# Cross attention with values ahead of keys, the context's transposes ahead of those of the probabilities, and the low part of the context last on VectorE

## What was changed

It reorders four instruction lists of a step. TensorE makes the values before the keys, and transposes the context of batch b+2 before the probabilities of batch b, not after them. ScalarE follows: values out, keys out, high part of the context, then the transposed probabilities. VectorE makes the low part of the context of batch b+2 at the end of step b, where it made it for batch b+1 after the maxima of step b; the low part of batch 1 is made once ahead of the steps. GpSimd's one wait before it overwrites the tiles of the context is now on the keys, which come last.

```diff
-            pool.wait_ge(s["v_ps"], B)
+            pool.wait_ge(s["k_ps"], B)
...
@@ ScalarE, step
                 if last:
                     load_table(ACT.Sqrt)
                 else:
+                    values(b + 1, 1 - par)
                     keys(b + 1)
-                    values(b + 1, 1 - par)
+                    if ctx:
+                        ctx_hi(b + 2)
                 probs_t(b)
-                if ctx and not last:
-                    ctx_hi(b + 2)
...
@@ VectorE, step
-            def step(b, par, first=False, second=False, last=False):
+            def step(b, par, first=False, second=False, last=False, ctx=True):
 
                 maxima(b)
-                if not last:
-                    ctx_lo(b + 1)
                 if not first:
                     take(b - 1, second)
                 normalise(b, par)
                 if not last:
                     last_key(b + 1)
                     probs_t(b)
+                    if ctx:
+                        ctx_lo(b + 2)
...
+            ctx_lo(1)
             dve.wait_ge(s["headsel_ready"], 1)
             step(0, 0, first=True)
...
-            step(B - 2, 0)
+            step(B - 2, 0, ctx=False)
...
@@ TensorE, step
                 else:
+                    values(b + 1)
                     keys(b + 1)
-                    values(b + 1)
+                    if ctx:
+                        pe.wait_ge(s["v_ready"], b + 2)
+                        ctx_t(par, pair)
                 probs_t(b, first)
-                if ctx and not last:
-                    pe.wait_ge(s["v_ready"], b + 2)
-                    ctx_t(par, pair)
```

## The computation

```python
def _L0_xattn_ref(x_q, x_kv, wq, bq, wk, bk, wv, bv, wo, bo):
    q = _split_heads(x_q @ wq.T + bq)
    k = _split_heads(x_kv @ wk.T + bk)
    v = _split_heads(x_kv @ wv.T + bv)
    scores = jnp.einsum('bhqd,bhkd->bhqk', q, k) * scale
    attn = jax.nn.softmax(scores, axis=-1)
    out = jnp.einsum('bhqk,bhkd->bhqd', attn, v)
    ...
    return out @ wo.T + bo
x = x + _L0_xattn_ref(_layernorm(x, axis=-1), ctx_1024, ...)
```

## Baseline

| what | value |
|---|---|
| time, median of 3 runs | 672.45 us (672.03 to 674.12) |
| time of the profiled execution | 673.26 us |
| its span | 671.5 us |
| busy over the span: TensorE, VectorE, ScalarE, GpSimd | 92%, 74%, 51%, 54% |
| busy in 160 to 180 us (20 us) | TensorE 17.86, VectorE 15.87, ScalarE 12.85, GpSimd 7.22 us |
| busy in 220 to 240 us (20 us) | TensorE 17.30, VectorE 17.13, ScalarE 12.35, GpSimd 11.65 us |
| granted TensorE clock in both stretches | 1.00 |

### One profiled run, no edit

One profiled execution on the slowest core, in us unless ns is written; L12 is line 12 of the kernel. 1 busy time (PEld: TensorE's weight loads), 2 busy tenths in 40 slices (PEclk: granted clock), 3 DMA queues, 4 the chain that ended last, 5 costly groups with the idle time before them and its releaser, 6 DMA issues.

```text
span 671.5 us, 13327 instructions
## 1 busy us (share of the span) xinstructions
PE 620.8 (92%) x4260; PEld 522.9 (78%) x4260; DVE 499.4 (74%) x931; ACT 345.5 (51%) x780; POOL 365.4 (54%) x393
## 2 busy tenths in 40 slices
PE   5998998999898889789999988999999999999997
PEld 4877877877777778678888877878888888888885
DVE  6578777877878898897777787747477777777773
ACT  4666666666666663253344356366444444444441
POOL 3444233433446583336666568027777777777950
PEclk9899999999999999989999999879999999999999
DMA  6221112112121100200000001001795555555501
GB/s 209 104 69 50 55 47 62 53 41 68 49 55 47 45 10 1 79 0 1 1 1 0 1 17 40 9 1 47 164 208 142 142 144 143 140 144 141 132 1 62
DMA packets 37820, 45.77 MB, mean 68 GB/s; under 512 B 6218, under 2 KB 29348, under 8 KB 37668
## 3 DMA queue, kind: packets, MB, share of 16 engines
q1 hardware_dynamic: 37796, 45.46, 25.7%
HBM read 44.14 MB, written 1.31 MB: 68 GB/s over the span
## 4 chain that ended last, share of the span: by engine, by line
PE 72%; DVE 16%; issue 7%; ACT 3%; DVEq 1%; DMA 1%
PE ps L1220 20%; PE ps L1221 18%; PE ps L1222 18%; PE ps L1315 4%; PE ps L1288 3%; DVE cT_lo L858 3%; PE ps L1257 2%; ACT sc L684 2%; PE ps L1436 2%; PE ps L1446 1%; DVE nmax L866 1%; DVE rsin L975 1%; DVE probs L881 1%; DVE rcos L970 1%; DVE oT_lo L1011 1%
## 5 line engine op out<-in xcount | busy, mean ns | idle before, releaser
L1150 DVE TENSOR_TENSOR h_lo<-hid,h_hi 128x512 fp32r<-128x512 f32 x80 | 72.5, 945 | 62.4 <-ACT h_hi L776 62.4
L495 POOL TENSOR_TENSOR w_hi<-w_raw,ones 128x256 fp32r<-128x256 f32 x80 | 76.4, 954 | 72.4 <-PE ps L1222 72.4
L776 ACT ACTIVATE h_hi<-hid 128x512 fp32r<-128x512 f32 x80 | 46.3, 624 | 80.9 <-PE ps L1222 78.6
L497 POOL TENSOR_TENSOR w_lo<-w_raw,w_hi 128x256 fp32r<-128x256 f32 x80 | 83.7, 1046 | 6.2
L390 POOL TENSOR_TENSOR qd<-q,halfmask 128x256 f32<-128x256 f32 x32 | 23.4, 731 | 115.3 <-PE ps L1288 95.5
L1166 DVE TENSOR_TENSOR hid<-hid,cwb 128x512 f32<-128x512 f32 x64 | 71.9, 1161 | 0.8 <-ACT hid L766 0.6
L766 ACT ACTIVATE hid<-ps,hbias 128x512 f32<-128x512 f32 x80 | 55.1, 689 | 33.5 <-PE ps L1222 30.8
L1220 PE MATMUL ps<-xT_hi,w_hi 128*128 128x512 f32 x160 | 64.0, 400 | 3.9 <-ACT sc L684 3.1
L599 ACT ACTIVATE probs<-ps,nmax 128x257 f32<-128x257 f32 x128 | 59.1, 474 | 15.5 <-DVE nmax L866 15.5
L483 POOL TENSOR_TENSOR rot<-rcos,rbias 128x512 f32<-128x512 f32 x28 | 36.0, 1287 | 54.4 <-DVE rcos L970 54.4
L1221 PE MATMUL ps<-xT_lo,w_hi 128*128 128x512 f32 x160 | 63.9, 400 | 0.0
(11 more groups left out here) (214 smaller groups left out, 1745.6 us busy)
## 6 DMA issues: line engine op xcount, KB each, us to landing
cwb<-cw_scratch SPq DMA_DIRECT2D x64, 256.0 KB, 3.9
c_raw<-in_ctx SPq DMA_DIRECT2D x32, 256.0 KB, 2.6
w_raw<-in_L_ffn_w SPq DMA_DIRECT2D x64, 128.0 KB, 3.5
wraw<-in_L_attn_qkv_w SPq DMA_DIRECT2D x24, 128.0 KB, 2.1
w_raw<-in_L_ffn_sw SPq DMA_DIRECT2D x16, 128.0 KB, 2.5
resid<-in_x SPq DMA_DIRECT2D x2, 512.0 KB, 4.1
w_raw<-in_L_attn_qkv_b SPq DMA_DIRECT2D x1, 1024.0 KB, 5.0
wraw<-in_L_attn_out_w SPq DMA_DIRECT2D x8, 128.0 KB, 2.0
```

The source lines that it names most:

```text
L495: nc.gpsimd.tensor_tensor(hi, raw, one, ALU.mult).then_inc(s["ffn_hi_ready"], 1)
L497: return nc.gpsimd.tensor_tensor(lo, raw, f32(hi), ALU.subtract)
L776: nc.scalar.activation(h_hi[par][:, i * HT:(i + 1) * HT], hid[par][:, i * HT:(i + 1) * HT], ACT.Copy)\
L1150: nc.vector.tensor_tensor(h_lo[par][:, cols], hid[par][:, cols], f32(h_hi[par][:, cols]), ALU.subtract)\
```

## Measured

The kernel now needs 2.8% less time.

The changed kernel took 653.43 us (median; 651.11 to 654.09) against 672.24 us, a ratio of 0.972 with a 95% interval from 0.969 to 0.975. The forecast was 651.5 us.

What follows compares the result with a forecast made beforehand. TensorE's wait on the low part goes, leaving VectorE as the limit, in a tie with TensorE. 17.6 us from about 22 steps and 3 us from the last eight, put at 21 us, give 651.5 us, range 643 to 660.

Steps and rivals of the forecast that it cites:

- the way to a slower kernel: Cross-attention steps: the late low part delays the next maxima, so TensorE waits 0.24 us more in 30 steps; chance 0.04 slower.
- 6.45 us plus 0.15 us for misfits: Cross-attention step: about 6.45 us of TensorE alone, plus 0.15 us a step for GpSimd's split and misfits.
- its worth of 0.96 us: Each cross-attention step: TensorE's weight-load wait on the context's low part, 0.96 us, goes from the 7.41 us step.
- VectorE's chain: Cross-attention step: maxima to low part without a pause, about 6.4 us with some 0.5 us of handovers, tying with TensorE.
- up to 1 us: Every fourth step: GpSimd's split of the mixed rows during VectorE's normalisation can cost up to 1 us.
- from 7.4 to 6.6 us: Cross attention before the last eight steps: about 22 steps shorten from 7.4 to 6.6 us, giving 17.6 us.
- The last eight steps, forecast 3 us: Last eight cross-attention steps: normalisation stays 2.3 us, VectorE's chain some 7.2 us against a 7.6 us step, gaining 3 us.

## Review

### Why the prediction was right

**The main cause.** TensorE sets the pace of most of the cross attention, and before the change it stood idle once in each step, 0.96 us in its weight loads and 0.71 us in its matmuls, because VectorE made the low part of the context only after the maxima of the same step. The changed kernel makes it a step ahead. The wait is gone from the trace (24.9 us in 26 waits between 60 and 260 us before, no such row after), ordinary steps fell from 7.35 to 6.48 us, and the 31 steps from 230.1 to 210.3 us. These 19.8 us, less a start that came 0.8 us later, are the 18.8 us in the medians to 0.3 us.

**Why all three moves were needed.** The prediction named the low part as what removes the wait and the other two as what makes room for it. The runs bear this out, and show how hard the condition is (values first alone and the early transposes alone were not run):

| what of the change is in | time, us | ordinary step, us |
|---|---|---|
| nothing | 672.2 | 7.35 |
| low part last on VectorE, alone | 678.6 | 7.25 |
| low part last and values first, without the early transposes of the context | 680.3 | 7.25 |
| values first and the early transposes, low part as before | 668.0 | 7.27 |
| low part last and the early transposes, keys first | 672.0 | 7.37 to 7.45 |
| all three | 653.4 | 6.48 |

With the low part alone moved, VectorE waits 1.42 us for the high part, begins the maxima 1.97 us after the scores instead of 0.74 us, and the loss comes back to TensorE as a wait on the normalised probabilities. That is the way to a slower kernel that the prediction had named as the strongest against it (about 680 us). It is real, though its sum was not: it had 0.24 us more in each of 30 steps, while the ordinary steps came out 0.10 us shorter than before and the loss lay in every fourth step (8.26 us) and in the last eight (3.8 us together). The early transposes are what closes it: the high part is then ready 0.5 us after the next scores begin, and VectorE waits 0.25 us. With keys first the early transposes wait 0.9 us on TensorE for the copy of the values out of the bank that they need, which eats the gain whole. Without the low part's move the two others win 4.1 us.

**The ordinary step, forecast 6.45 us plus 0.15 us for misfits.** It took 6.48 us. That the wait goes was right; its worth of 0.96 us was a little too high. The step fell by 0.87 us, of which 0.08 us came with the new order without the low part's move (7.35 to 7.27 us), and 0.79 us with that move, nearer to the 0.71 us that the matmuls had stood idle. The forecast came near because it also began too high, at 7.41 us and not 7.35. VectorE's chain, forecast at 6.4 us and a tie, is close to such a tie: where its normalisation takes 1.03 us longer the step gets 0.87 us longer, so VectorE had some 0.16 us to spare. In an ordinary step VectorE waits for TensorE 0.47 us before it copies the probabilities and for ScalarE 0.25 us before the low part, while TensorE waits for no other engine, but for 0.34 us in its weight loads ahead of the mix, which stood there before too.

**Every fourth step.** The forecast spread up to 1 us in every fourth step over all as a part of 0.15 us. It is sharper than that: five steps of the 22 keep their old 7.35 us, 0.87 us above the others, some 0.2 us on average. GpSimd's split of the mixed rows runs beside the normalisation and stretches it from 1.30 to 2.33 us. With the split cut to 4 of 128 columns these steps took 6.48 us too and the kernel 649.0 us, so this overlap costs 4.4 us of the gain that was to be had. The kernel before had an overlap in the same steps, but it stretched the normalisation only to 1.84 us, and its steps were no longer for it (7.35 us). The change itself made it worse. Before, VectorE began the normalisation at 147.90, 0.09 us ahead of the split; in the same step of the changed kernel the split began at 138.39, 0.09 us ahead of the normalisation. The split follows 0.21 us behind the end of `attnT` in both. The normalisation must also wait for the sums of the exponentials. Before they were there 0.7 us before `attnT` was done; now the low part stands ahead of the maxima, the maxima begin 1.41 us after the scores and not 0.74 us, and the last sum is there 0.05 us after `attnT`. All five such steps have this turn of the order. That the later sums brought it about is read from the timelines and was not tested. The forecast's "up to 1 us" was read from one of the last eight steps (2.32 us); for the ordinary fourth steps it came true only by this turn. For steps 1 to 23 the sum is 14.6 us of gain, where 22 steps "from 7.4 to 6.6 us", 17.6 us, were forecast; the step before was 7.35 us and not 7.4 (0.05 us in 22 steps, 1.2 us), and the steps after 6.69 us on average and not 6.6 (1.9 us).

**The last eight steps, forecast 3 us, measured 5.2 us (60.24 to 55.02 us).** This is the term that was mis-sized. The forecast kept the normalisation at 2.3 us, as it was there before. In the changed kernel it meets GpSimd's operations at another moment and takes 1.84 to 1.88 us in five of the eight. There GpSimd's operation, of 0.74 to 0.76 us, had begun 0.55 to 0.67 us ahead and was nearly over; in the five late steps of the kernel before in which the normalisation took 2.31 to 2.41 us, it had begun only 0.02 to 0.12 us ahead. One such normalisation of the changed kernel:

```profile
213.05 1.84 DVE L881 TENSOR_TENSOR probs<-probs,rsum 128x512 f32<-128x512 f32 x2
214.81 0.69 DVE L872 COPY kT<-kl 128x2 f32 x1
215.41 0.68 DVE L899 COPY probsT<-ps 128x512 f32<-128x512 f32 x1
```

That it is VectorE that bounds here was right: the chain of waits of the changed kernel between 205 and 220 us has no TensorE in it, and goes in a ring through maxima, exponentials, normalisation, the copies and the low part, 6.6 to 6.7 us a turn here (6.88 us on average over the eight steps) where 7.2 us were forecast:

```profile
210.23 0.61 DVE nmax L866
...
211.69 1.12 ACT probs L599 x5
...
213.66 1.23 DVE probs L881
...
215.41 0.59 DVE probsT L899
...
216.84 0.69 DVE nmax L866
```

**Why the total came so close.** That it missed by only 1.9 us is in part luck, since the errors have opposite signs: 3.0 us too much for the first 22 steps, 2.2 us too little for the last eight, and the sum of 20.6 us was rounded up to 21. The start of the steps came 0.8 us later in this pair of traces; over all the kernels tried it lay between 24.1 and 26.5 us, so no more is read into it. Everything behind the cross attention kept its time, as forecast (416.19 and 416.10 us).

### What to carry to other kernels

An operand that a stage makes for the next one belongs at the end of the step before, but only if its own inputs are ready there: moved alone it made this kernel 6.5 us slower, with the producers moved too 18.8 us faster. Before such a move follow the chain of the moved operation back over all engines and check each buffer that it needs (here the one PSUM bank that values and context share), since each of the two links left in its old place gave back the whole gain or more (672.0 and 680.3 us). And when the one wait that set the pace is gone, look again at the overlaps that it had hidden, and at which engine now comes first in them: an operation stretched by 0.54 us in every fourth step cost nothing before, and stretched by 1.03 us it cost 4.4 us after.

### What the runs showed of the hardware

Two operations of VectorE depend strongly on what GpSimd does beside them. The pair of normalising multiplications, both inputs in SBUF, took 1.30 us with GpSimd idle or in a short operation, 1.84 to 1.88 us and up to 2.4 us beside its elementwise work; the copy of 128x2 elements of the last key took 0.16 us alone and 0.69 us at such times. The maxima and the low part, which read PSUM, did not change (1.28 us and 0.86 to 0.88 us in either case). For the multiplications this agrees with the Trainium skill, "SBUF — State Buffer", section "Who interferes with whom": VectorE and GpSimd share a pair of ports, a VectorE instruction with two SBUF inputs contends with a GpSimd instruction that reads SBUF, and the one that holds the ports makes the other wait. The copy has one input, and why it is slow at such times is not shown here.

Which of the two starts first counts, by less than 0.1 us. In all five such steps of the kernel before, VectorE was 0.08 to 0.09 us ahead: its pair took 1.84 us and GpSimd's first operation 1.19 to 1.21 us. In all five of the changed kernel GpSimd was 0.08 to 0.11 us ahead: its first operation took 0.74 to 0.75 us and VectorE's pair 2.31 to 2.35 us. With keys first, one step in five had GpSimd ahead, by 0.01 us, and took 2.41 us; in the four others VectorE was level or ahead and took 1.84 us. The same section says that issue order decides who waits, and these traces agree.

Not expected was that two different edits give the same cycle: VectorE's move alone, and the changed kernel without its early transposes, differ in the order of values and keys, and their steps agree to 0.01 us (7.25 and 8.25 us). While the ring through the high part, the low part, the maxima and the probabilities sets the pace, the order of the two projections inside it does not count in these two runs.
